# Scores of alpha as three fp32r products of 128 columns, in place of one fp32 product, in a kernel of two graph layers

## The chip, the cores and the metric

One core of a Trainium2 chip. The metric is the device time of one execution in microseconds (us). "Profiled execution" is the one that the hardware profiler recorded; its rows are what is read below.

## What is computed

64 graphs of 128 nodes and 512 features go through two layers, each on a normalised and rectified input and added to the residual. The change is in the first layer, in its scores `alpha`:

```python
h = max(layernorm(x), 0)
# first layer
output = h @ weight
alpha = (h @ wq) @ (h @ wk).T              # per graph, 128 x 128
alpha = softmax(max(alpha, 0) * (adj != 0), axis=1)
x = x + alpha @ output
# second layer: 16 heads of 32, masked by adj
h = max(layernorm(x), 0)
q, k, v = h @ Wq + bq, h @ Wk + bk, h @ Wv + bv
x = x + softmax(where(adj == 0, -inf, q k^T / sqrt(32))) v @ Wo + bo
```

## The kernel before

The kernel works on pairs of graphs, 32 of them. All weights stay in SBUF. A product in full precision is done in two ways. Where both operands are kept as a high part and a low part of type fp32r (`hT0_hi`, `hT0_lo`), it is three fp32r products that add up in PSUM: hi x hi, hi x lo, lo x hi (`by_rows` with 512 columns of the moving operand, `by_columns` with 256, the two graphs of the pair side by side). Elsewhere it is one fp32 product. Alpha is of the second kind. `alpha_product` multiplies `hT0` (the transposed h) and `tT`, where t = h (wq wk^T), with wq wk^T formed once at the start as `m_hi`, `m_lo`. Each graph has its own product of 128 columns, and the 512 features take four of them, so a pair has eight.

Each engine has a queue of instructions that is written out by hand; semaphores join them. TensorE's order for one pair g of the second layer, with the first layer of the next pair n = g + 1 between: scores of the first half; the probabilities-by-values products of g - 1; `project_t(n, 0)` and `project_t(n, 1)`, which leave t in banks 7 and 6; a wait; `project_q(g, 3)` and `project_k(g, 3)`, which write bank 7; `project_o(g - 1, 0)`; `alpha_product(n)`, which writes bank 6; a transpose, the second half of the scores, and so on. The wait ahead of `project_q(g, 3)` is:

```python
if more:

    wait(pe, tT_ready, n, 2, 1)
project_q(g, 3)
```

ScalarE's queue in the same stretch has `copy_t(n, 0)` (bank 7 to `tT`), `att_hi(g - 1, 0)` and `att_hi(g - 1, 1)` (L458), the exponentials of one unit (L444), `copy_t(n, 1)`. VectorE's has two masked scores (L641), two maxima (L646), `att_lo(g - 1, 0)` and `att_lo(g - 1, 1)` (L661, which wait for att_hi), `masks(n)` (L571 to L584), the statistics of the next x (L545 to L553), two masked scores, `normalise(g, 0)` (L651, L653). Steps g = 1 to 30 have both a pair before them (`prev`) and one after (`more`). Alpha of pairs 0 and 1 is worked out at the start and in step 0. Lines that are named: L406 `copy_t`, L602 `lo_h0`, L608 `mask_alpha`, L629 `lo_h1` (the low part of h of the second layer, from PSUM), L809 to L811 `by_columns`, L797 to L799 `by_rows`, L858 `alpha_product`, L952 transposes of probabilities, L963 probabilities by values, L559 the normalised x.

Of the kernel before, what the change touches and what calls it, by code (L numbers as in the profile page):

```python
# [5 lines left out]
F32 = mybir.dt.float32  # L6
F32R = mybir.dt.float32r
# [5 lines left out]
P = 128  # L13
# [13 lines left out]
def graph_layers_kernel(nc, x, xT, adj, adjT, w0, wq0T, wk0T, wq1, bq1, wk1, bk1, wv1, bv1, wo1, bo1, out):  # L27
# [11 lines left out]
    with ctx:  # L39
        def sb(name, shape, dtype=F32):  # L40
            return ctx.enter_context(nc.sbuf_tensor(name, shape, dtype))

        def sem(name):
            return ctx.enter_context(nc.semaphore(name))
# [38 lines left out]
        hT0_lo = sb("hT0_lo", [P, C, PAIR, P], F32R)  # L83
        hT1_hi = sb("hT1_hi", [P, C, PAIR, P], F32R)
        hT1_lo = sb("hT1_lo", [P, C, PAIR, P], F32R)
        tT = sb("tT", [P, C, PAIR, P])
        alphaT = sb("alphaT", [P, PAIR, P])
        alpha_nmax = sb("alpha_nmax", [P, PAIR])
        alpha_sum = sb("alpha_sum", [P, PAIR])
# [70 lines left out]
        hT0_split = sem("hT0_split")  # L160
        t_done = sem("t_done")
        tT_ready = sem("tT_ready")
        alpha_done = sem("alpha_done")
        alpha_masked = sem("alpha_masked")
        alpha_max = sem("alpha_max")
# [205 lines left out]
        def _(act):  # L371
# [31 lines left out]

            def copy_t(n, k):
                wait(act, t_done, n, 2, k + 1)
                nc.scalar.activation(tT[:, 2 * k:2 * k + 2].rearrange("p c b n -> p (c b n)"),  # L406
                                     banks[:, t_bank[k]], ACT.Copy).then_inc(tT_ready, 1)

            def exp_alpha(n):
# [131 lines left out]
        def _(dve):  # L541
# [21 lines left out]
            def norm0_stats(n, parity):  # L563
                wait(dve, x_in, n, 16, 16)
                graph_stats(0, n, x_in_sb[:, parity], 0)
                graph_stats(0, n, x_in_sb[:, parity], 1)
                mean_var_eps(0, n)
# [32 lines left out]
            def lo_h0(n):  # L600
                wait(dve, hT0_hi_ready, n, 1, 1)
                nc.vector.tensor_tensor(hT0_lo[:], hT0[:], hT0_hi[:].bitcast(F32),  # L602
                                        ALU.subtract).then_inc(hT0_split, 1)

            def mask_alpha(n):
                wait(dve, mask_ready, n, 1, 1)
                wait(dve, alpha_done, n, 1, 1)
                nc.vector.scalar_tensor_tensor(alphaT[:].rearrange("p b n -> p (b n)"),  # L608
                                               banks[:, alpha_bank, 0:PAIR * P], 0.0,
                                               edgeT[:].rearrange("p b n -> p (b n)"),  # L610
                                               ALU.max, ALU.mult).then_inc(alpha_masked, 1)
                wait(dve, alpha_masked, n, 1, 1)
                nc.vector.tensor_reduce(alpha_nmax[:], alphaT[:], AXIS.X, ALU.max,
                                        negate=True).then_inc(alpha_max, 1)
# [58 lines left out]
            def split_lo_weight(i):  # L673
                hi, lo = split_into[i]
                dve.wait_ge(split_hi, i + 1)
                for k, raw in enumerate(staged[i]):
                    part = slice(k * C // len(staged[i]), (k + 1) * C // len(staged[i]))
                    last = nc.vector.tensor_tensor(lo[:, part], raw, hi[:, part].bitcast(F32), ALU.subtract)
                last.then_inc(split_done, 1)
# [11 lines left out]
            for r in range(C):  # L691
                m_row(r)
            split_lo_weight(W0)
            norm0_stats(1, 1)
            norm_apply(0, 1, x_in_sb[:, 1], xn0)
            split_lo_weight(WQ)
            mask_alpha(0)
            alpha_sums(0)
# [9 lines left out]
            norm_apply(1, 0, xs[:, 0], xn1)  # L708
            lo_h1(0, 0)
            lo_h1(0, 1)  # L710
            split_lo_weight(WV)
            split_lo_weight(WO)
            dve.wait_ge(bias_in, 16 * 4)
# [3 lines left out]
            def step(g, parity, prev, more, more2):  # L717
                n = g + 1
                mask_scores(g, parity, 0)
                if not prev:  # L720
                    row_max(g, 0)
                mask_scores(g, parity, 1)
                if prev:
                    row_max(g, 0)
                row_max(g, 1)
                if prev:
                    att_lo(g - 1, 0)
                    att_lo(g - 1, 1)
                if more:
                    masks(n, 1 - parity)  # L730
                if prev and more2:
                    norm0_stats(n + 1, parity)
                mask_scores(g, parity, 2)
                mask_scores(g, parity, 3)
                row_max(g, 2)
                normalise(g, 0)
                row_max(g, 3)
                normalise(g, 1)
                if not prev:
                    norm0_stats(n + 1, parity)  # L740
                if prev:
                    residual1(g - 1, 1 - parity, 0, o_bank)
                if more:
                    mask_alpha(n)
                mask_scores(g, parity, 4)
                normalise(g, 2)
                row_max(g, 4)
                normalise(g, 3)
                if not prev:
                    alpha_sums(n)  # L750
                mask_scores(g, parity, 5)
                if prev and more:
                    alpha_sums(n)
                if prev:
                    residual1(g - 1, 1 - parity, 1, o_bank)
                row_max(g, 5)
                mask_scores(g, parity, 6)
                normalise(g, 4)
                row_max(g, 6)
                if more:  # L760
                    residual0(n, 1 - parity, 0)
                mask_scores(g, parity, 7)
                if more:
                    residual0(n, 1 - parity, 1)
                    graph_stats(1, n, xs[:, 1 - parity], 0)
                    graph_stats(1, n, xs[:, 1 - parity], 1)
                    mean_var_eps(1, n)
                row_max(g, 7)
                if more:
                    norm_apply(1, n, xs[:, 1 - parity], xn1)  # L770
                normalise(g, 5)
                normalise(g, 6)
                if more:
                    lo_h1(n, 0)
                    lo_h1(n, 1)
                normalise(g, 7)
                if more2:
                    scale_h0(n + 1)
                    lo_h0(n + 1)
                if not more:  # L780
                    att_lo(g, 0)
# [12 lines left out]
        def _(pe):  # L794
# [57 lines left out]

            def alpha_product(n):

                wait(pe, tT_ready, n, 2, 2)
                for b in range(PAIR):
                    for c in range(C):
                        last = nc.tensor.matmul(banks[:, alpha_bank, chunk(b)], hT0[:, c, b], tT[:, c, b],  # L858
                                                start=(c == 0), stop=(c == C - 1))
                last.then_inc(alpha_done, 1)  # L860

            def project_hw(n, b):
# [165 lines left out]
            for c in range(3):  # L1028
                if c == 2:

                    pe.wait_ge(tT_ready, 4)
                project_q(0, c)
                project_k(0, c)

            def step(g, prev, more, more2):
# [7 lines left out]
                    project_t(n, 1)  # L1043
                if more:

                    wait(pe, tT_ready, n, 2, 1)
                project_q(g, 3)
                project_k(g, 3)
                if prev:
# [92 lines left out]
```

## Time and profile before

| | |
|---|---|
| time, median of 2 runs | 1514.67 us (1514.58 to 1514.77) |
| profiled execution, its own time | 1514.26 us |
| its span, first to last instruction | 1512.2 us |
| TensorE products busy | 1502.1 us, 99% |
| TensorE weight loads busy | 1320.7 us, 87% |
| VectorE busy | 996.7 us, 66% |
| ScalarE busy | 904.7 us, 60% |
| GpSimd busy | 194.2 us, 13% |
| granted TensorE clock | full throughout |

Busy time counts records of instructions. TensorE's products are pipelined: the record of one (280 ns at 256 columns) reaches over the start of the next, so the spacing of their starts is what a product costs, and the duration is not. Its weight loads are recorded apart (PEld), beside the products. An fp32 product that isn't a transpose is recorded as two loads and two products, an fp32r product and a transpose as one of each. An instruction on VectorE or ScalarE is likewise recorded a little longer than the time to the next.

### The profile page before, as it was taken

Reading aid. Unit: us, or ns where it says so; the run is one execution under the profiler, and the core shown is the slowest. Engines: PE = TensorE matmul, PEld = TensorE weight load, DVE = VectorE, ACT = ScalarE, POOL = GpSimd, SP = SyncE. Lnnn points to the kernel's source line nnn. Section 1 sums busy time; section 2 is a strip of 40 time slices with the busy share of each in tenths; the row PEclk is TensorE's granted clock in tenths of the full one; section 3 lists DMA queues with packets and bytes.
Section 4 is the critical chain, followed back from the end, with each engine's and each line's share of the span. In section 5 each row is a group of like instructions: output and inputs, shape, how many; then the busy total and the mean of one; then the engine's idle time right before and its main releaser. Section 6 shows DMA issues by size and latency. Waiting matters only on the chain.

```text
span 1512.2 us, 35167 instructions
## 1 busy us (share of the span) xinstructions
PE 1502.1 (99%) x12980; PEld 1320.7 (87%) x12980; DVE 996.7 (66%) x2127; ACT 904.7 (60%) x3117; POOL 194.2 (13%) x133
## 2 busy tenths in 40 slices
PE   9999999999999999999999999999999999999998
PEld 5898888998888988889988889888899888898887
DVE  5775676665676656766656766657666567665565
ACT  4565565565665655655655656556556556565566
POOL 0011111011101011110111010111101111101100
PEclk9999999999999999999999999999999999999999
DMA  6111121111111111111112110111111211112000
GB/s 219 60 49 51 49 56 42 42 35 49 56 42 49 34 49 49 56 42 42 35 49 56 42 49 28 55 49 56 42 42 35 49 56 42 51 34 47 22 15 29
DMA packets 65349, 73.50 MB, mean 49 GB/s; under 512 B 21168, under 2 KB 37552, under 8 KB 65328
## 3 DMA queue, kind: packets, MB, share of 16 engines
q1 hardware_dynamic: 63600, 72.95, 16.8%
q10 hardware_dynamic: 1728, 0.27, 0.1%
q8 instruction: 13, 0.21, 0.1%
q14 instruction: 8, 0.07, 0.0%
HBM read 56.37 MB, written 16.84 MB: 48 GB/s over the span
## 4 chain that ended last, share of the span: by engine, by line
PE 96%; DVE 2%; ACT 1%; DMA 1%; issue 0%; POOL 0%; SPq 0%; DVEq 0%
PE banks L809 12%; PE banks L810 12%; PE banks L811 12%; PE banks L798 12%; PE banks L797 11%; PE banks L799 11%; PE banks L952 7%; PE banks L924 5%; PE banks L963 4%; PE banks L858 4%; PE banks L873 3%; PE banks L821 2%; PE banks L1009 1%; DVE probs L653 0%; DMA probs<-in_L_gnn_Wo 0%; DVE probs L641 0%
## 5 line engine op out<-in xcount | busy, mean ns | idle before, releaser
L444 ACT ACTIVATE probs<-probs,nmax 128x128 f32<-128x128 f32 x1024 | 398.2, 398 | 61.2 <-DVE nmax L646 60.6
L641 DVE SCALAR_TENSOR_TENSOR probs<-banks,mask_add 128x512 f32<-128x512 f32 x256 | 169.9, 684 | 169.9 <-PE banks L963 163.9
L444 ACT ACTIVATION_READ_ACCUMULATOR probs<-probs,nmax 128x1 f32 x1024 | 201.2, 196 | 0.0
L653 DVE TENSOR_TENSOR probs<-probs,rsums 128x512 f32<-128x512 f32 x256 | 180.0, 703 | 8.7
L646 DVE TENSOR_REDUCE nmax<-probs 128x4 f32<-128x512 f32 x256 | 171.2, 679 | 0.1
L451 ACT ACTIVATE probs<-banks 128x512 f32<-128x512 f32 x256 | 144.2, 592 | 20.5 <-PE banks L952 18.6
L809 PE MATMUL banks<-hT_hi,wq_hi 128*128 128x256 f32 x512 | 149.7, 292 | 0.1
L809 PE MATMUL banks<-hT_hi,m_hi 128*128 128x256 f32 x512 | 146.9, 287 | 0.8 <-DVE hT_lo L602 0.6
L952 PE MATMUL banks<-ident,probs 128*128 128x128 f32 x1024 | 145.4, 274 | 0.9 <-DVE probs L653 0.9
L811 PE MATMUL banks<-hT_hi,wk_lo 128*128 128x256 f32 x512 | 143.5, 280 | 0.0
L810 PE MATMUL banks<-hT_lo,wq_hi 128*128 128x256 f32 x512 | 143.5, 280 | 0.0
L810 PE MATMUL banks<-hT_lo,wk_hi 128*128 128x256 f32 x512 | 143.4, 280 | 0.0
L811 PE MATMUL banks<-hT_hi,wq_lo 128*128 128x256 f32 x512 | 143.3, 280 | 0.0
L810 PE MATMUL banks<-hT_lo,m_hi 128*128 128x256 f32 x512 | 143.3, 280 | 0.0
L809 PE MATMUL banks<-hT_hi,wk_hi 128*128 128x256 f32 x512 | 143.3, 280 | 0.0
L811 PE MATMUL banks<-hT_hi,m_lo 128*128 128x256 f32 x512 | 143.3, 280 | 0.0
L952 PEld LDWEIGHTS banks<-ident,probs 128*128 128x128 f32 x1024 | 118.1, 141 | 26.9 <-issue 16.6
L406 ACT ACTIVATE tT<-banks 128x512 f32<-128x512 f32 x64 | 38.6, 603 | 157.1 <-PE banks L811 157.1
L420 ACT ACTIVATE hw<-banks,alpha_rsum 128x512 f32<-128x512 f32 x64 | 44.0, 688 | 146.8 <-PE banks L799 145.1
L436 ACT ACTIVATE qT<-banks,bq 128x256 f32<-128x256 f32 x128 | 60.7, 474 | 114.4 <-PE banks L811 113.2
L345 POOL TENSOR_TENSOR xT_sb<-xT_sb,norm_row 128x1024 f32<-128x1024 f32 x30 | 71.9, 2395 | 431.3 <-DMA norm_row<-norm_rows 431.3
L338 POOL TENSOR_TENSOR xs<-xs,bo 128x1024 f32<-128x1024 f32 x32 | 77.2, 2413 | 312.8 <-DVE hT_lo L602 310.5
(102 smaller groups left out, 3651.0 us busy)
## 6 DMA issues: line engine op xcount, KB each, us to landing
x_in_sb<-in_x SPq DMA_DIRECT2D x32, 512.0 KB, 3.5
out_x<-xs SPq DMA_DIRECT2D x31, 512.0 KB, 3.8
xT_sb<-in_xT SPq DMA_DIRECT2D x30, 512.0 KB, 3.3
norm_row<-norm_rows SPq DMA_DIRECT2D x30, 256.0 KB, 4.8
adj_sb<-in_adj SPq DMA_DIRECT2D x32, 128.0 KB, 2.2
adjT_sb<-in_adjT SPq DMA_DIRECT2D x32, 128.0 KB, 2.3
probs<-in_L_gnn_wq SPq DMA_DIRECT2D x4, 256.0 KB, 6.3
probs<-in_L_gnn_wk SPq DMA_DIRECT2D x4, 256.0 KB, 6.8
```

The source lines that it names most:

```text
L444: last = nc.scalar.activation(probs[:, u, j], probs[:, u, j], ACT.Exp, bias=nmax[:, u, j:j + 1], accum_out=sums[:, u, j:j + 1])
L451: nc.scalar.activation(probs[:, u].rearrange("p h q -> p (h q)"), banks[:, tr_bank[u]], ACT.Copy).then_inc(probsT_ready, 1)
L641: nc.vector.scalar_tensor_tensor(probs[:, u], banks[:, 0:HC, i * P:(i + 1) * P], SCALE, mask_b, ALU.mult, ALU.add).then_inc(score_masked, 1)
L646: nc.vector.tensor_reduce(nmax[:, u], probs[:, u], AXIS.X, ALU.max, negate=True).then_inc(max_ready, 1)
L653: nc.vector.tensor_tensor(probs[:, u], probs[:, u], rsums[:, u].rearrange("p (h a) -> p h a", a=1).to_broadcast([P, HC, P]), ALU.mult).the ...
L797: nc.tensor.matmul(bank_out, hi[:, c, b], weight_hi[:, c], start=(c == 0), stop=False)
L798: nc.tensor.matmul(bank_out, hi[:, c, b], weight_lo[:, c], start=False, stop=False)
L799: last = nc.tensor.matmul(bank_out, lo[:, c, b], weight_hi[:, c], start=False, stop=(c == C - 1))
L809: nc.tensor.matmul(region, weight_hi[:, c, cols], h_hi, start=(c == 0), stop=False)
L810: nc.tensor.matmul(region, weight_hi[:, c, cols], h_lo, start=False, stop=False)
L811: last = nc.tensor.matmul(region, weight_lo[:, c, cols], h_hi, start=False, stop=(c == C - 1))
L952: last = nc.tensor.transpose(banks[:, tr_bank[u], chunk(j)], probs[:, u, j], ident[:])
```

## The change

`tT` becomes `tT_hi` and `tT_lo`, both fp32r. ScalarE's `copy_t` writes `tT_hi` in place of `tT`. VectorE gets a new function `lo_t(n, k)`, twice a pair, which subtracts `tT_hi` from what stands in the bank and writes `tT_lo`. `alpha_product` has three fp32r products for each fp32 one, in the pattern of `by_columns` but of 128 columns each. TensorE waits for `tT_split` (of `lo_t`) at the three places where it waited for `tT_ready` (of `copy_t`).

```diff
--- before.py
+++ after.py
@@ -83,7 +83,8 @@
         hT0_lo = sb("hT0_lo", [P, C, PAIR, P], F32R)
         hT1_hi = sb("hT1_hi", [P, C, PAIR, P], F32R)
         hT1_lo = sb("hT1_lo", [P, C, PAIR, P], F32R)
-        tT = sb("tT", [P, C, PAIR, P])
+        tT_hi = sb("tT_hi", [P, C, PAIR, P], F32R)
+        tT_lo = sb("tT_lo", [P, C, PAIR, P], F32R)
         alphaT = sb("alphaT", [P, PAIR, P])
         alpha_nmax = sb("alpha_nmax", [P, PAIR])
         alpha_sum = sb("alpha_sum", [P, PAIR])
@@ -160,6 +161,7 @@
         hT0_split = sem("hT0_split")
         t_done = sem("t_done")
         tT_ready = sem("tT_ready")
+        tT_split = sem("tT_split")
         alpha_done = sem("alpha_done")
         alpha_masked = sem("alpha_masked")
         alpha_max = sem("alpha_max")
@@ -403,7 +405,7 @@
 
             def copy_t(n, k):
                 wait(act, t_done, n, 2, k + 1)
-                nc.scalar.activation(tT[:, 2 * k:2 * k + 2].rearrange("p c b n -> p (c b n)"),
+                nc.scalar.activation(tT_hi[:, 2 * k:2 * k + 2].rearrange("p c b n -> p (c b n)"),
                                      banks[:, t_bank[k]], ACT.Copy).then_inc(tT_ready, 1)
 
             def exp_alpha(n):
@@ -602,6 +604,13 @@
                 nc.vector.tensor_tensor(hT0_lo[:], hT0[:], hT0_hi[:].bitcast(F32),
                                         ALU.subtract).then_inc(hT0_split, 1)
 
+            def lo_t(n, k):
+                wait(dve, tT_ready, n, 2, k + 1)
+                nc.vector.tensor_tensor(tT_lo[:, 2 * k:2 * k + 2].rearrange("p c b n -> p (c b n)"),
+                                        banks[:, t_bank[k]],
+                                        tT_hi[:, 2 * k:2 * k + 2].rearrange("p c b n -> p (c b n)").bitcast(F32),
+                                        ALU.subtract).then_inc(tT_split, 1)
+
             def mask_alpha(n):
                 wait(dve, mask_ready, n, 1, 1)
                 wait(dve, alpha_done, n, 1, 1)
@@ -691,8 +700,10 @@
             for r in range(C):
                 m_row(r)
             split_lo_weight(W0)
+            lo_t(0, 0)
             norm0_stats(1, 1)
             norm_apply(0, 1, x_in_sb[:, 1], xn0)
+            lo_t(0, 1)
             split_lo_weight(WQ)
             mask_alpha(0)
             alpha_sums(0)
@@ -708,6 +719,8 @@
             norm_apply(1, 0, xs[:, 0], xn1)
             lo_h1(0, 0)
             lo_h1(0, 1)
+            lo_t(1, 0)
+            lo_t(1, 1)
             split_lo_weight(WV)
             split_lo_weight(WO)
             dve.wait_ge(bias_in, 16 * 4)
@@ -726,8 +739,12 @@
                 if prev:
                     att_lo(g - 1, 0)
                     att_lo(g - 1, 1)
+                if prev and more:
+                    lo_t(n, 0)
                 if more:
                     masks(n, 1 - parity)
+                if prev and more:
+                    lo_t(n, 1)
                 if prev and more2:
                     norm0_stats(n + 1, parity)
                 mask_scores(g, parity, 2)
@@ -852,11 +869,15 @@
 
             def alpha_product(n):
 
-                wait(pe, tT_ready, n, 2, 2)
+                wait(pe, tT_split, n, 2, 2)
                 for b in range(PAIR):
                     for c in range(C):
-                        last = nc.tensor.matmul(banks[:, alpha_bank, chunk(b)], hT0[:, c, b], tT[:, c, b],
-                                                start=(c == 0), stop=(c == C - 1))
+                        nc.tensor.matmul(banks[:, alpha_bank, chunk(b)], hT0_hi[:, c, b], tT_hi[:, c, b],
+                                         start=(c == 0), stop=False)
+                        nc.tensor.matmul(banks[:, alpha_bank, chunk(b)], hT0_hi[:, c, b], tT_lo[:, c, b],
+                                         start=False, stop=False)
+                        last = nc.tensor.matmul(banks[:, alpha_bank, chunk(b)], hT0_lo[:, c, b], tT_hi[:, c, b],
+                                                start=False, stop=(c == C - 1))
                 last.then_inc(alpha_done, 1)
 
             def project_hw(n, b):
@@ -1028,7 +1049,7 @@
             for c in range(3):
                 if c == 2:
 
-                    pe.wait_ge(tT_ready, 4)
+                    pe.wait_ge(tT_split, 4)
                 project_q(0, c)
                 project_k(0, c)
 
@@ -1043,7 +1064,7 @@
                     project_t(n, 1)
                 if more:
 
-                    wait(pe, tT_ready, n, 2, 1)
+                    wait(pe, tT_split, n, 2, 1)
                 project_q(g, 3)
                 project_k(g, 3)
                 if prev:
```

## Rows read from the trace of the kernel before

**Rows 1.** The page: busy time, granted clock in tenths, the chain that ended last

```profile
PE 1502.1 (99%) x12980; PEld 1320.7 (87%) x12980; DVE 996.7 (66%) x2127; ACT 904.7 (60%) x3117; POOL 194.2 (13%) x133
...
PEclk9999999999999999999999999999999999999999
...
PE 96%; DVE 2%; ACT 1%; DMA 1%; issue 0%; POOL 0%; SPq 0%; DVEq 0%
```

**Rows 2.** Waits of TensorE: us in total, times, longest; first and last of nine

```profile
PE banks L1001 <- DVE hw L686: 1.5, 1, 1.5
...
PE banks L809 <- DVE m_lo L683: 0.2, 1, 0.2
```

**Rows 3.** Weight loads by group: count, busy us, mean ns, idle before

```profile
L952 PEld LDWEIGHTS banks<-ident,probs 128*128 128x128 f32 x1024 | 118.1, 141 | 26.9 <-issue 16.6 <-DVE probs L653 1.6
...
L809 PEld LDWEIGHTS banks<-hT_hi,wq_hi 128*128 128x128 f32 x512 | 96.4, 188 | 4.5 <-issue 0.5 <-DVE hT_lo L629 0.2
...
L858 PEld LDWEIGHTS banks<-tT,hT 128*128 128x128 f32 x512 | 62.2, 192 | 2.8
...
L963 PEld LDWEIGHTS banks<-probs,v 128*32 128x32 f32 x2016 | 53.1, 110 | 4.3 <-issue 0.6
```

**Rows 4.** Timeline, TensorE, one pair: start, us, what; first of each group

```profile
745.06 0.28 PE L809 MATMUL banks<-hT_hi,wq_hi 128*128 128x256 f32 x1
...
747.88 0.39 PE L797 MATMUL banks<-wo_hi,attT_hi 128*128 128x512 f32 x1
...
750.66 1.95 PE L858 MATMUL banks<-tT,hT 128*128 128x128 f32 x16
...
752.45 0.60 PE L952 MATMUL banks<-ident,probs 128*128 128x128 f32 x4
```

**Rows 5.** Timeline, TensorE's weight loads in the same stretch

```profile
745.06 0.19 PEld L810 LDWEIGHTS banks<-hT_lo,wq_hi 128*128 128x128 f32 x1
...
745.18 0.19 PEld L811 LDWEIGHTS banks<-hT_hi,wq_lo 128*128 128x128 f32 x1
```

**Rows 6.** Timeline, ScalarE and VectorE in the same pair

```profile
742.44 0.60 ACT L406 ACTIVATE tT<-banks 128x512 f32<-128x512 f32 x1 [5.17 <-PE banks L811]
...
742.93 1.56 ACT L458 ACTIVATE attT_hi<-banks,bv 128x256 fp32r<-128x256 f32 x4
...
743.80 1.66 DVE L661 SCALAR_TENSOR_TENSOR attT_lo<-banks,bv,attT_hi 128x256 fp32r<-128x256 f32 x4 [2.74 <-ACT attT_hi L458]
...
745.38 0.28 DVE L571 TENSOR_SCALAR edge<-adj_sb 128x256 f32<-128x256 int32 x1
...
746.95 0.29 DVE L584 TENSOR_SCALAR edgeT<-adjT_sb 128x256 f32<-128x256 int32 x1
...
750.96 0.69 DVE L653 TENSOR_TENSOR probs<-probs,rsums 128x512 f32<-128x512 f32 x1
```

**Rows 7.** Group of VectorE instructions like the new ones

```profile
L629 DVE SCALAR_TENSOR_TENSOR hT_lo<-banks,hT_hi 128x512 fp32r<-128x512 f32 x64 | 41.2, 686 | 29.4 <-ACT hT_hi L426 29.3
```

**Rows 8.** Timeline, all engines, a restart of TensorE at the start

```profile
43.31 1.08 ACT L426 ACTIVATE hT_hi<-banks 128x512 fp32r<-128x512 f32 x2
...
43.93 1.29 DVE L629 SCALAR_TENSOR_TENSOR hT_lo<-banks,hT_hi 128x512 fp32r<-128x512 f32 x2 [1.44 <-ACT hT_hi L426]
...
44.77 0.36 PE L809 MATMUL banks<-hT_hi,wq_hi 128*128 128x256 f32 x1
...
44.96 0.28 PE L810 MATMUL banks<-hT_lo,wq_hi 128*128 128x256 f32 x1
```

**Rows 9.** Timeline, the last such pair: VectorE, then TensorE

```profile
1438.25 0.28 DVE L571 TENSOR_SCALAR edge<-adj_sb 128x256 f32<-128x256 int32 x1
...
1437.92 0.28 PE L809 MATMUL banks<-hT_hi,wq_hi 128*128 128x256 f32 x1
```

**Rows 10.** Timeline, the first alpha products: VectorE, then TensorE

```profile
27.32 1.00 DVE L559 TENSOR_SCALAR xT_sb<-x_in_sb,mean_var,rstd 128x512 f32<-128x512 f32 x2 [0.81 <-POOL rstd L329]
...
29.34 1.95 PE L858 MATMUL banks<-tT,hT 128*128 128x128 f32 x16
```

## The prediction

> **What bounds the kernel now.** I read the chain that ended last first, then the waits, then the order of one graph pair in the timeline. TensorE is busy for 99% of the span and carries 96% of the chain [rows 1]. Its waits come in nine kinds, the longest 1.5 us, 6.2 us together (1.5 + 1.1 + 1.1 + 0.9 + 0.6 + 0.3 + 0.3 + 0.2 + 0.2), and a query for 700 to 1400 us returns none at all; the longest stands in [rows 2]. Its clock is granted in full throughout [rows 1]. So in the loop TensorE goes from one group of products to the next without a gap. Whatever makes its stream of instructions longer is paid in full, and so is every wait put into it; work of VectorE and ScalarE costs nothing as long as it stays ahead of TensorE. Three things must therefore be known: what a product costs in spacing (not in the duration of its record, since records overlap), what the new wait of TensorE is for, and whether VectorE has its two new instructions done by then.
>
> **The products removed.** One pair has 8 fp32 products of alpha. They stand in the trace as 16 records, since every fp32 product that isn't a transpose has two (512 loads of L858, and as many products, for 32 pairs x 8 products [rows 3]). They run from 750.66 to 752.45 us [rows 4]: 1.79 us, 0.112 us a record, 0.224 us a product. All of it lies on the path.
>
> **The products added.** 24 fp32r products of 128 columns a pair. No row shows an fp32r product under 256 columns, so I bound its price. Those of 256 columns: 24 from 745.06 to 747.88, 0.1175 us each; those of 512: 12 from 747.88 to 750.66, 0.232 us each [rows 4]. That is proportional to columns, with nothing fixed in it, so 128 columns would stream in 0.058 us. But each product has a weight load of its own. The load of 128 columns takes 188 ns, that of 32 columns (L963) 110 ns [rows 3]: 78 ns for 96 columns, so 104 ns for 128 and some 84 ns of latency. A load starts with the start of the product before it (745.06 and 745.18 [rows 5]): one load ahead, no more. So the spacing should be the longer of load and stream: 0.104 us at least, though the stream needs only 0.058. At most, if the load were never the bound for 256 columns but nearly so, it is their 0.1175. The records of alpha itself have the same load shape and 0.112 us, and I take that as the nearest: 24 x 0.112 = 2.69 us, against 1.79, is +0.90 us a pair (bounds 24 x 0.104 = 2.50, +0.71, and 24 x 0.1175 = 2.82, +1.03). For 32 pairs: **+28.7 us** (22.7 to 33.0). Three narrow products in place of one lose because what they have to shed, streaming, isn't what would bind them: the count of loads goes from 16 to 24.
>
> A rule of the Trainium skill speaks for less. "TensorE: Matmul & The Clock Gate", section "Back-to-back issue gap", has some 81 ns a product for a stream of load and product pairs of 128 columns. By it the estimate would be 24 x 0.081 = 1.94 us, +0.15 a pair and +5 us in all, in place of +28.7. No row here has such a pair with 128 columns of weights under 0.104 us by the reckoning above, and I keep to the rows.
>
> **The new instructions on VectorE.** lo_t, twice a pair, 128x512, one operand in PSUM and one in SBUF, out in fp32r. The like of it is L629: 686 ns [rows 7]. Back to back they take some 0.60 us of the queue. They add 64 x 0.69 = 44 us of busy time to an engine that is busy for 66% of the span [rows 1]; that by itself is hidden. ScalarE has the same instructions as before, with another output type: two L426 of the same size, which write fp32r, take 1.08 us [rows 8], and a copy_t that writes fp32 has 0.49 us to the next instruction and a duration of 0.60 [rows 6], together 1.09, so zero.
>
> **The new wait, where the other half of the loss is.** TensorE waited for copy_t(n, 0) on ScalarE ahead of project_q(g, 3), since that product overwrites bank 7. It now waits for lo_t(n, 0), which reads the same bank. In VectorE's queue lo_t(n, 0) stands behind att_lo(g-1, 1). That waits for att_hi on ScalarE, which stands behind copy_t(n, 0), which in turn waits for the first half of project_t. The rows [rows 6]: copy_t starts at 742.44, the four att_hi follow from 742.93, the four att_lo run from 743.80, and the next instruction of VectorE (L571) starts at 745.38. The new one takes that place and ends at 745.38 + 0.69 = 746.07. TensorE starts project_q(g, 3) at 745.06 [rows 4] without any wait; copy_t was done 2 us before. How it starts again after a wait on VectorE is seen at the beginning: the first L629 ends about 43.93 + 0.69 = 44.62, the first product is at 44.77, 0.15 us later, and the second at 44.96, 0.19 after it in place of 0.12 [rows 8]. So the first product comes at 746.22 and the restart loses another 0.07: 746.22 - 745.06 + 0.07 = **1.23 us of standstill a pair**. The chain begins with project_t's own end on TensorE and comes back to it, so it doesn't heal as pairs go by. At the other end of the loop it is the same: L571 at 1438.25, project_q at 1437.92 [rows 9], 0.33 us apart against 0.32 above. Bounds: 1.0 us (an end of the record earlier than shown, VectorE's 0.60 spacing in place of its duration, no loss at the restart) and 1.4 (0.1 us more for the added semaphore traffic on VectorE, and 0.1 at the restart). It happens in the steps with a pair before and one after, g = 1 to 30: 30 x 1.23 = **+36.9 us** (30 to 42). Queued behind the waiting project_q are project_k, project_o and alpha's products: all shift by it.
>
> **What else moves.** lo_t(n, 1) stands behind the masks, whose last row is at 746.95, so it runs at about 747.2 + 0.6 + 0.69, done by 748.6; alpha starts at 750.66 + 1.23, so its wait costs nothing. VectorE is 1.2 us later from there on, TensorE 1.23 and after alpha 2.1. The tightest user is the first transpose at 752.45 [rows 4], which needs the normalised tile of 750.96 + 0.69 = 751.65 [rows 6]: 0.8 us of slack before, 0.8 - 1.2 + 2.1 = 1.7 after. Memory traffic is unchanged. At the start, alpha(0) begins at 29.34; VectorE's lo_t(0, 1) follows the two L559 that run from 27.32 [rows 10] to about 28.3 and are themselves 0.6 us later for lo_t(0, 0), so it ends at 28.9 + 0.69 and TensorE goes on at 29.7: +0.3 us. lo_t(1, 0) and lo_t(1, 1) lie in a stretch in which VectorE waits for the first scores. Zero for them, and for the 0.9 us of the first two pairs no discount.
>
> **The sum.** Profiled execution: 1514.26 us (2.1 around the span of 1512.2), 0.4 under the median of the runs shown. 1514.3 + 28.7 + 36.9 + 0.3 = **1580 us**, 4.3% slower. With its own bounds: 1514.3 + 22.7 + 30 = 1567 to 1514.3 + 33.0 + 42 = 1589.
>
> **The rivals.**
> Full fp32 pace: an fp32r product this narrow isn't streamed once but goes at the pace of the fp32 products that it replaces. For it: no row has fp32r at fewer than 256 columns, so the single pass is seen only from there up; the only full-size products of 128 columns take 0.224 us. Against: nothing in 512 and 256 columns hints at a fixed minimum. Price: 24 x 0.224 = 5.38 us, +3.59 a pair, +115 us; with the standstill 1514.3 + 115 + 37 = 1666 (24 x 0.213 to 24 x 0.234, with 30 and 42 of standstill: 1650 to 1679). Chance 0.30.
> Load, then stream, with no overlap at this width: 0.104 + 0.058 = 0.162 us, 3.89 a pair, +67 us, 1618. The alpha records (load of 104 and stream of 107 ns in 112) speak against it. Chance 0.07.
> No standstill: if VectorE reached lo_t(n, 0) before 744.9, the new wait would be free. It can't by the rows, unless ScalarE's att_hi go first. 1514.3 + 28.7 + 0.3 = 1543, +1.9%, within what can be told. Chance 0.06.
> The other side, not slower: a quick load. Transposes load 128 columns in 141 ns (L952), 47 less than the others [rows 3], so 57 ns in place of 104. If fp32r weights beside narrow products load so, a product costs 0.058 us, 24 of them 1.40, and each pair gains 0.39: -12.5 us. Beside the standstill that is 1514.3 - 12.5 + 37 = 1539, +1.6%; it decides the sign within the 2% (30 us) at a spacing below (1.79 - 7/32)/24 = 0.065 us. Chance 0.05. The same page of the Trainium skill, section "Weight-path perf modes", has a fast load for 128 weights of any type but fp32, which would let fp32r in. The trace speaks against its being at work: fp32r weights load in 188 ns, fp32 ones in 192 [rows 3]. Quick load and no standstill together give 1502, chance 0.02.
>
> **How the numbers follow.** Load-bound with the standstill has 0.50. Cases from 1567 to 1589 and 1618 and most of 1650 to 1679 have to be in the range; what is left out is quick load (0.07 in both forms), no standstill (0.06) and the edges. Range 1555 to 1672; the likeliest case's own is 1567 to 1589. A measurement of this kernel can tell some 2% from no change. Faster by more: 0.02 (neither form reaches it, so only what I haven't thought of). Within 2%: 0.11. Slower by more: 0.87.
>
> **What the profile after will show.** 24 records a pair at alpha, not 16, and the time from first to next group 2.7 us (5.4 for full pace, 1.4 for a quick load). Idle of about 1.1 us ahead of project_q(g, 3), released by VectorE's subtraction, 30 times; TensorE's waits from 6 us to some 40. VectorE busy about 1041 us, no new waits of TensorE elsewhere. The prediction is wrong if the spacing isn't the load's, or if the split of the first half of t is ready before TensorE gets there.

## The result, and the profile after

The changed kernel takes 1578.16 us (median of 2 runs, 1578.13 to 1578.20) against 1514.67: a ratio of 1.042, 95% interval 1.0403 to 1.0436. The forecast was 1580. The profiled execution took 1578.13 us, its span 1576.3, 64.1 more than before. The page of the changed kernel, for [rows 1]:

```profile
span 1576.3 us, 35743 instructions
...
PE 1540.1 (98%) x13236; PEld 1350.6 (86%) x13236; DVE 1038.6 (66%) x2191; ACT 902.1 (57%) x3117; POOL 193.6 (12%) x133
...
PEclk9999999999999999999999999999999999999999
...
PE 88%; DVE 6%; issue 2%; ACT 2%; another core or an unknown queue 0%; POOL 0%; ACTq 0%; DVEq 0%
```

TensorE has 256 products more and VectorE 64 instructions and 42 us of busy time more, and TensorE is at full clock. The chain is 88% TensorE and no longer 96%: VectorE has come into it. The waits of TensorE (us in total, times, longest), for [rows 2]:

```profile
PE banks L826 <- DVE tT_lo L609: 26.8, 30, 0.9
```

A first line that was not there before: 30 waits for VectorE's `tT_lo`, one a step, 0.9 us each. Of the other lines one is new, a single wait of 0.4 us for `xs`, which comes up again below. The timeline of TensorE in one pair (start, us, what), for [rows 4]:

```profile
775.51 0.28 PE L828 MATMUL banks<-hT_hi,m_lo 128*128 128x256 f32 x1
776.69 0.39 PE L826 MATMUL banks<-hT_hi,wq_hi 128*128 128x256 f32 x1 [0.89 <-DVE tT_lo L609]
776.91 0.28 PE L827 MATMUL banks<-hT_lo,wq_hi 128*128 128x256 f32 x1
...
779.61 0.40 PE L814 MATMUL banks<-wo_hi,attT_hi 128*128 128x512 f32 x1
...
782.41 0.22 PE L875 MATMUL banks<-tT_hi,hT_hi 128*128 128x128 f32 x1
782.47 0.27 PE L877 MATMUL banks<-tT_lo,hT_hi 128*128 128x128 f32 x1
782.58 0.27 PE L879 MATMUL banks<-tT_hi,hT_lo 128*128 128x128 f32 x1
...
784.92 0.28 PE L879 MATMUL banks<-tT_hi,hT_lo 128*128 128x128 f32 x1
785.04 0.62 PE L973 MATMUL banks<-ident,probs 128*128 128x128 f32 x4
```

Two stretches are longer. Ahead of project_q(g, 3) the last product of project_t starts at 775.51 and would have been followed at 775.63; the next starts at 776.69, 1.06 us late, and the one after it 0.22 us later in place of 0.12. And alpha has 24 records from 782.41 to 785.04, 2.63 us, where 16 took 1.79. Each load (the engine PEld) starts with a product that is one ahead, as in [rows 5]:

```profile
782.41 0.19 PEld L877 LDWEIGHTS banks<-tT_lo,hT_hi 128*128 128x128 f32 x1
782.52 0.19 PEld L879 LDWEIGHTS banks<-tT_hi,hT_lo 128*128 128x128 f32 x1
```

and has the duration of the others, for [rows 3]:

```profile
L875 PEld LDWEIGHTS banks<-tT_hi,hT_hi 128*128 128x128 f32 x256 | 49.0, 191 | 1.9 <-DVE tT_lo L609 0.5
```

VectorE in the same pair, for [rows 6]:

```profile
774.38 1.66 DVE L670 SCALAR_TENSOR_TENSOR attT_lo<-banks,bv,attT_hi 128x256 fp32r<-128x256 f32 x4 [2.74 <-ACT attT_hi L460]
775.95 0.68 DVE L609 TENSOR_TENSOR tT_lo<-banks,tT_hi 128x512 fp32r<-128x512 f32 x1
776.55 0.29 DVE L573 TENSOR_SCALAR edge<-adj_sb 128x256 f32<-128x256 int32 x1
```

The split takes exactly the place of L573 (L571 before) behind the four att_lo and ends at 775.95 + 0.68 = 776.63, 0.06 us ahead of TensorE's restart.

The distance from one group of probability-by-value products to the next is the length of a pair. It is 46.20 us before (range over most pairs 46.17 to 46.21) and 48.25 after (48.22 to 48.29). Cut at the first record of each kind of product, one pair of each kernel gives:

| stretch of a pair, us | before | after | difference |
|---|---|---|---|
| project_t, with the standstill | 5.74 | 6.80 | 1.06 |
| project_q, project_k (chunk 3) | 2.81 | 2.92 | 0.11 |
| alpha | 1.78 | 2.63 | 0.85 |
| transpose 0 | 0.53 | 0.56 | 0.03 |
| all others | 35.34 | 35.34 | 0.00 |

The first group of probability-by-value products starts 1.7 us later than before (92.44 against 90.70 us), which is the start; one pair in the middle, from 768.01 us, is 0.67 us longer than the rest, once; 30 x 2.05 = 61.5 and these two make 63.9 of the 64.1. The longer pair has its surplus behind a transpose at 792.78: the next product waits for `xs`, which VectorE (L679) adds only at 793.08 after 2.67 us of idleness, released by something that the profile calls "remote". What that is stays open. The pair at the same place of the loop is longer in the profiles of e2, e3, e4, e6, e7 and e9 too, by 0.4 to 3.7 us.

### The profile page after: what moved, and what is told of

The parts are those of the page before. It is cut to its first block, busy times and chain, and to the rows that moved or that the text cites. A ratio compares the mean times of both kernels' runs of the same rounds, so it can differ in the third digit from the quotient of the medians.

```text
span 1576.3 us, 35743 instructions
## 1 busy us (share of the span) xinstructions
PE 1540.1 (98%) x13236; PEld 1350.6 (86%) x13236; DVE 1038.6 (66%) x2191; ACT 902.1 (57%) x3117; POOL 193.6 (12%) x133
## 4 chain that ended last, share of the span: by engine, by line
PE 88%; DVE 6%; issue 2%; ACT 2%; another core or an unknown queue 0%; POOL 0%; ACTq 0%; DVEq 0%
PE banks L814 11%; PE banks L815 11%; PE banks L816 11%; PE banks L826 11%; PE banks L828 9%; PE banks L827 9%; PE banks L973 7%; PE banks L945 4%; PE banks L984 4%; PE banks L894 3%; DVE attT_lo L670 2%; PE banks L838 2%; PE banks L877 2%; PE banks L879 2%; PE banks L875 2%
## 5 line engine op out<-in xcount | busy, mean ns | idle before, releaser
L826 PE MATMUL banks<-hT_hi,wq_hi 128*128 128x256 f32 x512 | 152.9, 299 | 26.8 <-DVE tT_lo L609 26.8
L408 ACT ACTIVATE tT_hi<-banks 128x512 fp32r<-128x512 f32 x64 | 38.5, 602 | 157.4 <-PE banks L828 157.4
L826 PEld LDWEIGHTS banks<-hT_hi,wq_hi 128*128 128x128 f32 x512 | 96.3, 188 | 37.2 <-DVE tT_lo L609 33.0
```

The source lines that it names most:

```text
L826: nc.tensor.matmul(region, weight_hi[:, c, cols], h_hi, start=(c == 0), stop=False)
```

## The experiments

Each was timed beside the kernel before, whose median was 1514.4 to 1515.1 us in these runs. "Pair" is the length of a pair in the loop, read as above.

| run | time, us | ratio to before, 95% interval | pair, us |
|---|---|---|---|
| kernel before | 1514.67 | | 46.20 |
| changed kernel | 1578.16 | 1.042 (1.0403 to 1.0436) | 48.25 |
| e1_split_first | 1542.89 | 1.0186 (1.0169 to 1.0203) | 47.07 |
| e2_wait_alone | 1551.20 | 1.0244 (1.0227 to 1.0261) | 47.38 |
| e3_load_64 | 1546.33 | 1.0208 (1.0179 to 1.0238) | 47.06 |
| e4_stream_64 | 1589.12 | 1.0491 (1.0460 to 1.0521) | 48.25, some 49.8 |
| e5_split_later | 1678.01 | 1.1079 (1.1057 to 1.1102) | 51.3 to 52.8, the first 50.1 |
| e6_split_first_fp32 | 1523.07 | 1.0055 (1.0038 to 1.0072) | 46.43 |
| e7_two_products | 1553.09 | 1.0253 (1.0223 to 1.0283) | 47.34 |
| e8_split_in_masks | 1596.81 | 1.0544 (1.0526 to 1.0561) | 48.90 |
| e9_mask_alpha_first | 1516.10 | 1.0010 (1.0000 to 1.0019) | 46.20 |
| e10_parts_side_by_side | 1533.34 | 1.0124 (1.0108 to 1.0141) | 46.70 |

**e1_split_first: the standstill taken away.**

```diff
+                if prev and more:
+                    lo_t(n, 0)
                 if prev:
                     att_lo(g - 1, 0)
                     att_lo(g - 1, 1)
-                if prev and more:
-                    lo_t(n, 0)
```

> The changed kernel with lo_t(n, 0) moved ahead of the two att_lo in VectorE's queue; nothing else. My theory: the standstill ahead of project_q(g, 3) comes only from the place of lo_t(n, 0). At its new place copy_t(n, 0) is done 1.3 us before att_lo can start, so the split ends some 2 us before TensorE needs it and att_lo is not later than before: the wait of 26.8 us goes to 0, the pair falls by 1.16 us, 30 x 1.16 = 35 us, to 1543 us. What stays is the price of the products, about 27 us over the kernel before. Rival (VectorE is simply too full with two more instructions a pair): att_lo or the softmax is late in its place, and the time stays above 1560.

1542.89 us, for an expected 1543. The wait for `tT_lo` is gone from the list. VectorE's timeline shows why the move is free:

```profile
663.26 0.69 DVE L609 TENSOR_TENSOR tT_lo<-banks,tT_hi 128x512 fp32r<-128x512 f32 x1 [2.01 <-ACT tT_hi L408]
663.99 1.66 DVE L670 SCALAR_TENSOR_TENSOR attT_lo<-banks,bv,attT_hi 128x256 fp32r<-128x256 f32 x4
```

VectorE waits here for ScalarE in any case: 2.74 us ahead of att_lo in the changed kernel, 2.01 us ahead of the split now. The split fills the rest of that gap, and att_lo starts 1.36 us after copy_t (662.63), the distance that it has in the kernel before. So 35 of the 63 us were the order of two queue entries.

**e2_wait_alone: the standstill without the new products.** The fp32 product of before, fed by an fp32 `tT`; `lo_t` and TensorE's waits as in the changed kernel. The split's result is zero and no product reads it.

```diff
-                        nc.tensor.matmul(banks[:, alpha_bank, chunk(b)], hT0_hi[:, c, b], tT_hi[:, c, b],
...
+                        last = nc.tensor.matmul(banks[:, alpha_bank, chunk(b)], hT0[:, c, b], tT[:, c, b],
+                                                start=(c == 0), stop=(c == C - 1))
```

> The fp32 products of the kernel before, with the added instructions and the added wait of the changed one: lo_t subtracts an fp32 copy from the bank, and its result (zero) is used by no product. My theory: the standstill costs 1.16 us in 30 pairs whatever the products are, 1514.3 + 35 = 1549 us, and the wait ahead of project_q(g, 3) is 0.89 us long 30 times. Rival (the loss is in the products alone, and a standstill beside them is made up elsewhere): 1514 to 1520.

1551.20 us: 36.8 over the kernel before, for an expected 35. The wait of the changed kernel is there to the digit:

```profile
PE banks L826 <- DVE tT_lo L609: 26.8, 30, 0.9
```

Nothing of it is made up elsewhere: a pair is 1.18 us longer than before, and the pair of e1 is 1.18 shorter than that of the changed kernel.

**e6_split_first_fp32: VectorE's added work alone.** e2 with the order of e1.

> The kernel before with the added instructions of VectorE alone: fp32 products, lo_t(n, 0) ahead of att_lo, its result (zero) used by no product. My theory: 44 us more of busy time on VectorE are hidden but for the start, 1514 to 1517 us. Rival (the added instructions cost something of their own, so that the changed kernel's products are cheaper than their spacing says): 1520 or more.

1523.07 us: 8.7 over the kernel before, outside what my theory said. No wait of TensorE is listed that would explain it, but a pair is 0.23 us longer, and the cut by groups puts all of it between transpose 1 and project_o(g - 1, 1). First VectorE, then TensorE, then both in the kernel before:

```profile
665.24 0.68 DVE L679 TENSOR_TENSOR xs<-xs,banks 128x512 f32<-128x512 f32 x1
665.83 0.41 DVE L617 SCALAR_TENSOR_TENSOR alphaT<-banks,edgeT 128x256 f32<-128x256 f32 x1
```

```profile
665.75 0.66 PE L969 MATMUL banks<-ident,probs 128*128 128x128 f32 x4
666.39 0.47 PE L814 MATMUL banks<-wo_hi,attT_hi 128*128 128x512 f32 x1
```

```profile
753.57 0.42 DVE L608 SCALAR_TENSOR_TENSOR alphaT<-banks,edgeT 128x256 f32<-128x256 f32 x1
...
754.08 0.66 PE L952 MATMUL banks<-ident,probs 128*128 128x128 f32 x4
754.49 0.47 PE L797 MATMUL banks<-wo_hi,attT_hi 128*128 128x512 f32 x1
```

project_o(g - 1, 1) overwrites bank 6 and waits for mask_alpha (L617), which ends at 665.83 + 0.41 = 666.24; TensorE goes on at 666.39, 0.15 later, the time that a restart took in [rows 8]. Transpose 1 to project_o is 0.64 us here and 0.41 before. A short wait like this lies under the record of the product before it, so the list of waits does not show it. Against transpose 1 mask_alpha starts 0.59 us later than before (0.08 us after it; it was 0.51 ahead), which is the split of the second half; the first one runs in a gap. In e2, e1 and the changed kernel TensorE comes to project_o later too, by 1.2 us of standstill, by 0.85 us of longer alpha and by both; their pairs are 1.18, 0.87 and 2.05 us longer than before, which leaves no room for a wait of 0.23.

**e9_mask_alpha_first: the test of that.**

```diff
-                if prev:
-                    residual1(g - 1, 1 - parity, 0, o_bank)
                 if more:
                     mask_alpha(n)
+                if prev:
+                    residual1(g - 1, 1 - parity, 0, o_bank)
```

> e6_split_first_fp32 with mask_alpha(n) ahead of residual1(g - 1, 0) in VectorE's queue. Theory formed after e6: its 0.23 us a pair are project_o(g - 1, 1) waiting for mask_alpha, which the two splits made 1.2 us later; with mask_alpha 0.6 us earlier the wait goes, and the time is 1515 to 1517 us. Rival (0.23 us a pair come from the splits' traffic in PSUM or SBUF and not from a wait): 1522 to 1524, as e6.

1516.10 us, and the pair is back at 46.20. mask_alpha was 0.6 us late and not the 1.2 that I had written, but the 0.23 us were a wait; of the splits' traffic the pair shows no cost. With both entries in the right order, two more instructions a pair on VectorE cost 1.4 us of 1515, and not in every pair: the profiled execution has one pair of 47.58 us, with the wait for `xs` (1.1 us), and a start that is 0.8 us later.

**e8_split_in_masks and e5_split_later: the dose.** `lo_t(n, 0)` behind the first two instructions of `masks(n)`, and behind all of them.

```diff
# e8, in masks(n, parity, split); split is prev; the call in the step goes
                 nc.vector.tensor_reduce(has_edge[:], edge[:], AXIS.X, ALU.max).then_inc(edge_any, 1)
+                if split:
+                    lo_t(n, 0)
# e5, in the step
-                if prev and more:
-                    lo_t(n, 0)
                 if more:
                     masks(n, 1 - parity)
+                if prev and more:
+                    lo_t(n, 0)
```

> The changed kernel with lo_t(n, 0) moved behind the first two instructions of masks(n) (L573, L575; they take 0.77 us of VectorE's queue), a smaller dose than e5_split_later, whose standstill of 2.7 us was followed by stretches at the lower clock. My theory: each us in VectorE's queue ahead of the split is paid one for one, and the surplus of e5 was the clock: the pair grows by 0.77 us, 30 x 0.77 = 23 us, 1601 us, at a clock of 1.00, if the standstill of 1.8 us is not long enough to lower it. Rival (the standstill costs more than its length at any length): 1615 or more with the clock in full.

> The changed kernel with lo_t(n, 0) moved behind the six instructions of masks(n), which take 1.86 us of VectorE's queue (745.38 to 747.24 in the kernel before). My theory: TensorE pays each of them one for one, 30 x 1.86 = 56 us more than the changed kernel, 1634 us, the wait at about 2.75 us. Rival (part of it is hidden, since VectorE's later work has slack and pairs overlap): under 1610.

e8 took 1596.81 us, 18.7 over the changed kernel; I had said 23. In its timeline the split starts at 687.04, 0.65 us after the place that it had (686.39), where I had 0.77: the 0.12 is a gap that VectorE had between L575 and the next instruction, now filled.

```profile
686.39 0.28 DVE L573 TENSOR_SCALAR edge<-adj_sb 128x256 f32<-128x256 int32 x1
...
687.04 0.68 DVE L611 TENSOR_TENSOR tT_lo<-banks,tT_hi 128x512 fp32r<-128x512 f32 x1
```

30 x 0.65 = 19.5 and the pair grew by 0.65. The waits, first of e8, then of e5:

```profile
PE banks L826 <- DVE tT_lo L611: 46.4, 30, 1.5
```

```profile
PE banks L826 <- DVE tT_lo L609: 79.9, 30, 2.7
```

e5 took 1678.01 us, 99.8 over the changed kernel where 56 were expected. Its standstill is as foretold (longest 2.7 us; project_t with it 8.56 us, 1.76 more than the changed kernel, 30 x 1.76 = 53 us). The rest, 47 us, goes with the clock, whose mean is 0.966. One pair of e5 in four stretches: up to the end of the standstill, project_q and project_k, project_o, and on; the columns are from, to, length, busy time of each engine, granted clock, traffic.

```profile
core 0: us, PE busy (x) PEld busy (x) DVE busy (x) ACT busy (x) POOL busy (x), PEclk, DMA share, GB/s
709.98:720.43 10.45, 7.79 (x117) 7.38 (x113) 6.42 (x17) 5.44 (x22) 0.00 (x0) 0.97 0.00 0
720.43:725.72 5.29, 5.29 (x25) 5.29 (x26) 5.06 (x12) 0.14 (x2) 0.70 (x1) 0.50 0.22 50
725.72:728.93 3.21, 3.21 (x13) 2.58 (x13) 1.04 (x3) 2.37 (x10) 0.00 (x0) 0.85 0.00 0
728.93:760.00 31.07, 31.07 (x220) 26.83 (x219) 19.39 (x38) 18.96 (x63) 4.20 (x3) 1.00 0.19 59
```

project_q and project_k take 5.29 us in place of 2.92, at half the clock (1.2 of 2.4 GHz); project_o 3.21 in place of 2.79. In e8 the standstill is 1.55 us and every pair stays at full clock:

```profile
687.77 0.39 PE L826 MATMUL banks<-hT_hi,wq_hi 128*128 128x256 f32 x1 [1.55 <-DVE tT_lo L611]
```

```profile
720.43 0.58 PE L826 MATMUL banks<-hT_hi,wq_hi 128*128 128x256 f32 x1 [2.66 <-DVE tT_lo L609]
```

So the 1.55 us of e8 cost their own length in every pair, and the 2.66 us of e5 cost their length and as much again in the pair shown (2.37 + 0.42 = 2.8; 1.3 to 2.8 in the others). The first of e5's thirty cost its length alone, at full clock, and its pair is 50.05 us:

```profile
102.90:108.00 5.10, 5.08 (x34) 4.67 (x35) 4.87 (x12) 1.90 (x9) 0.70 (x1) 1.00 0.26 55
```

The length of a standstill thus doesn't settle by itself whether the clock falls. The Trainium skill, "TensorE: Matmul & The Clock Gate", section "HAM oscillation — how this bites in real kernels", says that idle time between bursts of products lets the clock fall back to half. The trace agrees in the pair of the four stretches, with 0.50 right behind the standstill, and shows with the first pair that it need not.

**e3_load_64 and e4_stream_64: what sets the 0.111 us of a narrow product.** e3 cuts the weights of alpha's products to 64 columns, e4 the moving operand.

```diff
# e3, arguments of the first of three products; the other two likewise
-    banks[:, alpha_bank, chunk(b)], hT0_hi[:, c, b], tT_hi[:, c, b]
+    banks[0:P // 2, alpha_bank, chunk(b)], hT0_hi[:, c, b, 0:P // 2], tT_hi[:, c, b]
# e4, likewise
+    banks[:, alpha_bank, b * P:b * P + P // 2], hT0_hi[:, c, b], tT_hi[:, c, b, 0:P // 2]
```

> The changed kernel with the weights of alpha's 24 products cut to 64 columns (the first 64 nodes of each graph as rows of alpha's result; the other 64 rows are left out, so alpha is not computed in full), moving operand 128 columns as before. My theory (the weight load sets the spacing): the load falls to about 52 ns, the stream of 0.058 us becomes the bound, 24 x 0.058 = 1.4 us a pair in place of 2.63, 32 x 1.2 = 39 us less, 1539 us. Rival A (a narrow fp32r product streams at nearly twice the price a column, the load does not matter) and rival B (a least price of some 0.11 us for any fp32r product): the spacing stays 0.111, 1578 us.

> The changed kernel with the moving operand of alpha's 24 products cut to 64 columns (half of alpha's columns are left out), weights 128 columns as before. My theory (load): spacing stays at 0.111, 1578 us. Rival A (streaming at twice the price a column): 0.056, 24 x 0.056 = 1.34 us a pair, 32 x 1.3 = 41 us less, 1537 us. Rival B (a least price): 1578 us, which e3 tells from my theory.

e3, its loads and then its products:

```profile
L875 PEld LDWEIGHTS banks<-tT_hi,hT_hi 128*64 128x64 f32 x256 | 34.3, 134 | 1.9 <-DVE tT_lo L609 0.5
```

```profile
670.88 0.22 PE L875 MATMUL banks<-tT_hi,hT_hi 128*64 128x128 f32 x1
...
671.96 0.22 PE L875 MATMUL banks<-tT_hi,hT_hi 128*64 128x128 f32 x1
```

The load falls from 191 to 134 ns and the spacing from 0.111 to 0.060 us (18 products from 670.88 to 671.96), near the stream's price for 128 columns, 0.058. Alpha takes 1.44 us. The time, 1546.33, is 7 us over what I had said: the pair is 1.19 shorter than the changed kernel's, but two pairs of the profiled execution are 3.7 and 2.9 us longer than the rest. Both have the wait for `xs`, longer than in the changed kernel. VectorE, then TensorE, then the granted clock behind the first of the two waits:

```profile
775.93 0.69 DVE L679 TENSOR_TENSOR xs<-xs,banks 128x512 f32<-128x512 f32 x1 [3.68 <-remote]
...
776.67 0.50 PE L814 MATMUL banks<-w_hi,hT_hi 128*128 128x512 f32 x1 [1.90 <-DVE xs L679]
...
1392.82 0.50 PE L814 MATMUL banks<-w_hi,hT_hi 128*128 128x512 f32 x1 [2.71 <-DVE xs L679]
```

```profile
776.67:780.30 3.63, 3.62 (x10) 2.82 (x11) 2.52 (x5) 0.07 (x1) 0.00 (x0) 0.57 0.79 182
```

Behind 1.90 us of waiting the clock fell, and behind 2.71 us it stayed at 1.00 (1392.82 to 1396.00): the longer wait made the shorter surplus. e4:

```profile
690.98 0.19 PE L875 MATMUL banks<-tT_hi,hT_hi 128*128 128x64 f32 x1
691.01 0.27 PE L877 MATMUL banks<-tT_lo,hT_hi 128*128 128x64 f32 x1
691.12 0.28 PE L879 MATMUL banks<-tT_hi,hT_lo 128*128 128x64 f32 x1
691.23 0.28 PE L875 MATMUL banks<-tT_hi,hT_hi 128*128 128x64 f32 x1
```

Half the columns to stream, and the spacing stays at 0.11 us; alpha takes 2.59 us for 2.63. A doubled price of streaming is contradicted by both, and a least price for any fp32r product by e3. One rival is left: 64 columns of weights also make 64 rows of result, and a price by the rows of the result was not varied alone. For the load speaks that its record fell by 57 ns where the spacing fell by 51. Most of e4's 11 us over the changed kernel go with the clock again: its mean is 0.992, six of its pairs take some 49.8 us (6 x 1.6 = 9.6), one 49.0, with the wait for `xs`, and the others 48.25. In a long pair at 150 to 163 us the clock is full behind the standstill and up to the end of alpha at 158.1, and 0.65 in the 4.9 us after it. So here it fell right behind the narrowed products, some 8 us after the standstill of 0.90.

The Trainium skill, "TensorE: Matmul & The Clock Gate", section "LDWEIGHTS (loading the stationary operand)", gives a load as its columns over 1.2 GHz, so an estimate of 107 ns for 128 and 53 for 64. The trace agrees: 0.111 us a product where the load binds, and 0.060 at 64, where load and stream are too close to tell which binds. The 81 ns a product of the Trainium skill's section "Back-to-back issue gap", which would have made the sum 24 us smaller, the fp32r weights of this kernel don't reach; the measured 0.111 decides.

**e7_two_products: is a product a product.** Without hi x lo, 16 a pair.

> The changed kernel without the hi x lo product of alpha (a part of the precision is left out), 16 fp32r products a pair in place of 24. All theories with a price a product: 8 x 0.111 = 0.89 us a pair less, 32 x 0.89 = 28 us, 1550 us, and 16 such products take the same 1.78 us as the 8 fp32 products of the kernel before (1.79). Rival: the last term is dearer or cheaper than the others (it has the same weights as the first, so its load might be spared): less than 20 or more than 36 us.

1553.09 us, 25.1 less. Alpha takes 1.74 us for 2.63, 0.89 less, as expected; 32 x 0.89 = 28.5, and one pair of 51.15 us, 3.8 longer than the rest, gives some of it back: a wait of 1.96 us for `xs`, and a clock of 0.68 behind it (1396 to 1400 us). Sixteen narrow fp32r products cost what eight fp32 products did (1.78). Both show 16 loads; what binds the fp32 ones no run here tried. The repeated weights (hT0_hi twice in a row) spare no load.

**e10_parts_side_by_side: fewer loads for the same sum.** On top of e1 and e9.

```diff
-        tT_hi = sb("tT_hi", [P, C, PAIR, P], F32R)
-        tT_lo = sb("tT_lo", [P, C, PAIR, P], F32R)
+        tT_parts = sb("tT_parts", [P, C, PAIR, 2, P], F32R)
...
+                        wide = (banks[:, alpha_bank, 2 * b * P:2 * (b + 1) * P], hT0_hi[:, c, b],
+                                tT_parts[:, c, b].rearrange("p a n -> p (a n)"))
...
+                        last = nc.tensor.matmul(banks[:, alpha_bank, 2 * b * P:(2 * b + 1) * P], hT0_lo[:, c, b],
+                                                tT_parts[:, c, b, 0], start=False, stop=False)
...
+                nc.vector.tensor_copy(alphaT[:], halves[:, :, 1]).then_inc(alpha_second, 1)
...
+                nc.vector.tensor_tensor(alphaT[:], halves[:, :, 0], alphaT[:], ALU.add).then_inc(alpha_added, 1)
```

> e1_split_first and e9's order, with both parts of t side by side in one tensor: hT0_hi multiplies them in one product of 256 columns, hT0_lo multiplies the high part in one of 128, so 16 products and 16 loads a pair in place of 24. VectorE adds the two halves (two more instructions ahead of the mask). My theory (the count of loads sets the price): 8 x 0.1175 + 8 x 0.111 = 1.83 us a pair, 0.80 less than 2.63, so 32 x 0.80 = 26 us under e1, 1517 us, or up to 1529 if VectorE's longer way to the mask keeps project_o(g - 1, 1) waiting for up to 0.4 us a pair. It does not beat the kernel before, whose alpha takes 1.78. Rival (the 256-wide product costs two of 128, 0.22 us): no gain over e1, 1543.

1533.34 us, 9.6 less than e1 and 4 over the end of what I expected. TensorE, then VectorE:

```profile
667.66 0.28 PE L884 MATMUL banks<-tT_parts,hT_hi 128*128 128x256 f32 x1
...
669.51 0.60 PE L981 MATMUL banks<-ident,probs 128*128 128x128 f32 x4
...
671.14 0.66 PE L981 MATMUL banks<-ident,probs 128*128 128x128 f32 x4
672.04 0.47 PE L820 MATMUL banks<-wo_hi,attT_hi 128*128 128x512 f32 x1 [0.25 <-DVE alphaT L623]
```

```profile
670.56 0.42 DVE L619 COPY alphaT<-banks 128x256 f32<-128x256 f32 x1
671.01 0.42 DVE L621 TENSOR_TENSOR alphaT<-banks,alphaT 128x256 f32<-128x256 f32 x1
671.47 0.42 DVE L623 SCALAR_TENSOR_TENSOR alphaT<-alphaT,edgeT 128x256 f32<-128x256 f32 x1
```

Alpha took 669.51 - 667.66 = 1.85 us as foretold, and the whole gain on TensorE is there (0.78 of 0.80). What spoils it is the longer way to the mask: copy, add and mask end at 671.47 + 0.42 = 671.89, and project_o starts at 672.04, 0.90 us after transpose 1 in place of 0.41. A pair is 0.50 us longer than before, 15 us in all, and the loop starts 3.3 us later (94.03 for 90.70): 18.3 of the 18.7 over the kernel before. No version with the three products beat the kernel before: with the loads brought back to 16 a pair, alpha is level with the 8 fp32 products and the second operand still has to be split and the sum added.

## Why the prediction was right

**What bounds the kernel.** Right: TensorE without gaps, every added microsecond paid. e8, e2 and e1 each moved the time by what they did to TensorE, within 0.1 us a pair. Its waits grew from 6 to 33 us in the list and not to some 40, as the list has 0.89 us for each standstill of 1.06, and one new kind, for `xs`, came where none was forecast.

**Price of a narrow product.** Right in kind and close in size: 0.111 us measured for 0.112 taken, bound by the load, which e3 and e4 show by changing load and stream apart, but for the rows of the result. Alpha cost 0.85 us a pair more, not 0.90: its first spacing is 0.06 (782.41 to 782.47), which fits a load of the first product that runs under the 512 columns before it, but was not tried. In the 30 steps 25.5 us for the 27.0 of the sum. The rival of full fp32 pace, to which I gave 0.30, had nothing behind it but a missing row; 2.63 us a pair and not 5.38 settle it.

**The standstill.** Right in place and mechanism (e1 removes it, e2 has it alone): 1.06 + 0.11, 1.17 us for the 1.23. The restart came 0.06 us after the end of VectorE's record and not 0.15. 30 x 1.17 = 35 for 36.9.

**VectorE's added work.** This step was too simple. "That by itself is hidden" fails in e6: project_o(g - 1, 1) waits 0.23 us a pair for mask_alpha. Its slack before was 0.59 - 0.23, some 0.36 us, and the first transpose, with 0.8 us, which I called the tightest user, was not. In the changed kernel the miss did no harm, since the standstill and the longer alpha shift TensorE by 2.0 us there and the splits shift mask_alpha by 1.2. In e2 the standstill alone is cover enough: its pair is longer by the 1.18 us of the standstill and no more. Only with both gone, in e6, was it a term.

**The start and the rest.** The loop begins 1.7 us later, for 0.3 + 2 x 0.90 = 2.1 in the sum. But the makeup was another: 0.8 of it are there before alpha(0) (the group of w_hi products starts at 27.36 for 26.54). That much is scatter: e8, which has the same instructions up to there, starts this group at 26.56, and its loop 0.9 us after the kernel before. So the agreement of 1.7 with 2.1 is in part luck. No term of mine had the 0.03 us a pair at transpose 0 (0.9 us in all) or the one longer pair (0.67). So 25.5 + 35.1 + 0.9 + 1.7 + 0.7 = 63.9 stand against 65.9.

**The chances.** They are one slip off: the cases that end within 2% have 0.06, 0.05 and 0.02, together 0.13, and the forecast gives 0.11 there, since the quick load without standstill (1502 us, 0.8% less) is not faster by more than 2%. The range doesn't change by it.

## What to carry to other kernels

Price a product by the longer of its weight load and its stream, which fits every fp32r shape seen here, and count loads: three narrow products in place of one two-load fp32 product raised the loads by half here, and what they save in streaming is hidden behind them. When an engine that runs without gaps is made to wait for another queue, follow that queue entry by entry: here the place of one instruction cost more than the products that were the change, and moving it ahead of the two att_lo gave all of its own part back. For each instruction put into a busy queue, look at every user behind it that TensorE waits for, not only the next one.

## What the runs showed that I had not expected

A standstill can have a second price, through the granted clock, and its length does not tell which do: none at 1.55 us in e8, none at 2.66 in the first pair of e5 and at 2.71 in e3, but 2.8 us at 2.66 in the pair of e5 with the four stretches, and a clock of 0.57 behind 1.90 us in e3. Halving the streams of alpha (e4) made the kernel 11 us slower and not faster, at a mean clock of 0.992. The list of waits misses short ones: 0.23 us a pair in e6 lie wholly under the record of the product before, and of the 0.49 us in e10 the row shows 0.25. And the start of a product's record can come before its own load is through (782.47 against a load from 782.41 of some 0.1 us), so single gaps between records mislead and whole groups don't.
